# The image mask of an attention kernel moves from a matmul of its own into two rows of the query and key operands

## The edit

The two tiles `mask_q` and `mask_k`, their zeroing and filling on VectorE, and the mask matmul are taken out. The query and key operands get rows 96 and 97, which hold the mask; they are filled once, at the start, by two DMAs on ScalarE's queue from the same array in HBM. Of the keys' rows there are 2 x 192 pieces of 32 floats, of the queries' rows 2 x 8 pieces of 128 floats. The evictions that fill the operands write rows 0 to 95 as before. A score stage waits for the two DMAs and for the keys.

```diff
-        msk = sb("msk", [2, P + H * QT])
-        mask_q = sb("mask_q", [FC, P], BF16)
-        mask_k = sb("mask_k", [FC, H * QT], BF16)
...
-        qT, kT = (qk[0:FC, i * NC_ * TG * P:(i + 1) * NC_ * TG * P].rearrange("p (c n) -> p c n", c=NC_) for i in range(2))
+        qT, kT = (qk[0:FC + 2, i * NC_ * TG * P:(i + 1) * NC_ * TG * P].rearrange("p (c n) -> p c n", c=NC_) for i in range(2))
...
-        kbd = big[0:FC].rearrange("p (c h n) -> p c h n", c=NC_, h=HC)
+        kbd = big[0:FC + 2].rearrange("p (c h n) -> p c h n", c=NC_, h=HC)
...
         @block.scalar
         def _(act):
-            act.dma_start(msk[:], masks).then_inc(s_masks, 16)
             act.dma_start(wheads[:], w_qkv1).then_inc(s_wheads, 16)
             act.dma_start(wqkv1[FC:FC + 1], b_qkv1).then_inc(s_wq1, 16)
+            act.dma_start(qT[FC:FC + 2].rearrange("p c (t q) -> p (c t) q", q=P),
+                          masks[:, 0:P].unsqueeze(1).broadcast_to([2, NC_ * TG, P])).then_inc(s_mask_rows, 16)
+            act.dma_start(kbd[FC:FC + 2].rearrange("p c h (g k) -> p (c h g) k", k=QT),
+                          masks[:, P:P + QT].unsqueeze(1).broadcast_to([2, NC_ * HC * TG * 4, QT])).then_inc(s_mask_rows, 16)
...
-            s0.done(nc.vector.memset(mask_q[:], 0.0))
-            s0.done(nc.vector.memset(mask_k[:], 0.0))
...
-            dve.wait_ge(s_masks, 16)
-            s0.done(nc.vector.tensor_copy(mask_q[0:2], msk[:, 0:P]))
-            s0.done(nc.vector.tensor_copy(mask_k[0:2], msk[:, P:]))
...
             def scores(a, t, g):
 
+                pe.wait_ge(s_mask_rows, 32)
                 pe.wait_ge(S["kbd"], nth(f"qk{a}", t, g))
-                mm(bank(t)[:, 0:H * QT], mask_q[:], mask_k[:], start=True, stop=False, skip_group_check=True)
                 for c in range(NC_):
                     for q in range(4):
                         tok = slice(t * P + q * QT, t * P + (q + 1) * QT)
                         ins = mm(bank(t)[q * QT:(q + 1) * QT, c * HC * QT:(c + 1) * HC * QT], qT[:, c, tok],
-                                 kbd[:, c, :, tok], start=False, stop=(c == NC_ - 1), skip_group_check=True)
+                                 kbd[:, c, :, tok], start=True, stop=True, skip_group_check=True)
                 ins.then_inc(S["score"], 1)
```

More of the change, by code:

```diff
@@ L242, in sems @@
             return [sem(n) for n in names.split()]
-        s_const, s_masks, s_ln_gb = sems("s_const s_masks s_ln_gb")
+        s_const, s_mask_rows, s_ln_gb = sems("s_const s_mask_rows s_ln_gb")
         s_wtok, s_wtok_rest, s_wheads, s_wq1, s_wlater, s_wmoe = sems("s_wtok s_wtok_rest s_wheads s_wq1 s_wlater s_wmoe")
@@ L486, in take_qk @@
                 act.wait_ge(S["k_mm"], n)
-                nc.scalar.activation(kT[:, :, tokens(t)], chunks_of(bank(t)), ACT.Copy).then_inc(S["k_ev"], 1)
+                nc.scalar.activation(kT[0:FC, :, tokens(t)], chunks_of(bank(t)), ACT.Copy).then_inc(S["k_ev"], 1)
                 for h in range(HC - ACT_HEADS, HC):
-                    nc.scalar.activation(kbd[:, :, h, tokens(t)], chunks_of(bank(t)), ACT.Copy, scale=hmask[0:FC, h:h + 1])
+                    nc.scalar.activation(kbd[0:FC, :, h, tokens(t)], chunks_of(bank(t)), ACT.Copy, scale=hmask[0:FC, h:h + 1])
                 act.wait_ge(S["q_mm"], n)
-                nc.scalar.activation(qT[:, :, tokens(t)], chunks_of(bank(t, True)), ACT.Copy).then_inc(S["q_ev"], 1)
+                nc.scalar.activation(qT[0:FC, :, tokens(t)], chunks_of(bank(t, True)), ACT.Copy).then_inc(S["q_ev"], 1)
             def take_v(a, t, g):
@@ L621, in keys @@
                 for h in range(HC - ACT_HEADS):
-                    ins = nc.vector.tensor_scalar(kbd[:, :, h, tokens(t)], kT[:, :, tokens(t)], hmask[0:FC, h:h + 1],
+                    ins = nc.vector.tensor_scalar(kbd[0:FC, :, h, tokens(t)], kT[0:FC, :, tokens(t)], hmask[0:FC, h:h + 1],
                                                   None, ALU.mult)
```

## What the kernel has to compute

```python
h = tok(x, W)                                             # (64, 16, 192)
h = layernorm(h + attn(h))                                # first attention, 12 heads of 16
# inside the ffn: layernorm, second attention, layernorm, top-2 of 8 experts
scores = einsum('bihd,bjhd->bhij', q, k) / scale          # per image b
p = softmax(scores, axis=-1)
attn = einsum('bhij,bjhd->bihd', p, v)
```

## Where the time went without the edit

| what | value |
|---|---|
| median of 3 runs | 290.12 us |
| the profiled execution, its own time | 290.62 us |
| span of the profiled execution | 288.8 us |
| TensorE matmuls busy | 234.4 us (81%) |
| VectorE busy | 157.6 us (55%) |
| ScalarE busy | 158.2 us (55%) |
| GpSimd busy | 86.7 us (30%) |
| chain that ended last: TensorE, VectorE, ScalarE | 49%, 26%, 8% |
| chain that ended last: DMA | 5% |

### Its profile

How to read it: one execution, slowest core, us unless ns; L and a number is a source line. 1 busy time by engine, 2 the same in 40 slices (tenths; PEclk the granted TensorE clock), 3 DMA queues, 4 the chain that set the end, 5 groups by cost and what they waited for, 6 DMA issues and landing times.

```text
span 288.8 us, 7042 instructions
## 1 busy us (share of the span) xinstructions
PE 234.4 (81%) x2192; PEld 203.7 (71%) x2193; DVE 157.6 (55%) x593; ACT 158.2 (55%) x511; POOL 86.7 (30%) x101
## 2 busy tenths in 40 slices
PE   8997898696699789887635699999999999999300
PEld 8974587474697558666424499999999999999200
DVE  4388888858509888887866023324333342432244
ACT  1478677634327866783430376566666656664004
POOL 5000370014650027101465004334242433424413
PEclk9999999959589999997955599999999999999855
DMA  7899999999990000000041203231323323231373
GB/s 238 247 332 329 336 353 252 233 237 230 236 297 3 0 0 0 0 0 0 3 164 61 61 0 52 37 57 28 57 43 43 52 33 57 33 53 19 39 218 109
DMA packets 30828, 32.80 MB, mean 114 GB/s; under 512 B 3207, under 2 KB 27001, under 8 KB 30812
## 3 DMA queue, kind: packets, MB, share of 16 engines
q1 hardware_dynamic: 25526, 27.80, 35.3%
q0 software_dynamic: 4080, 3.97, 9.3%
q10 hardware_dynamic: 1206, 0.83, 0.9%
HBM read 18.95 MB, written 13.64 MB: 113 GB/s over the span
## 4 chain that ended last, share of the span: by engine, by line
PE 49%; DVE 26%; ACT 8%; issue 6%; DMA 5%; POOL 4%; SPq 1%; ACTq 0%; DVEq 0%; POOLq 0%
PE ps L1019 17%; PE ps L1007 11%; DVE sb_big L630 8%; PE ps L1011 7%; PE ps L873 4%; DVE sb_big L622 4%; PE ps L954 3%; POOL rows_in L429 2%; DVE sb_mx L636 2%; DVE sb_sc L638 2%; DMA sb_xin<-patches 2%; PE ps L878 1%; ACT sb_qk L487 1%; ACT sb_big L490 1%; POOL sb_rstd L403 1%
## 5 line engine op out<-in xcount | busy, mean ns | idle before, releaser
L453 POOL DMA_INDIRECT acc<-sb_xin,sb_tok_g x23 | 36.1, 1571 | 78.4 <-DVE sb_xin L799 78.4
L550 ACT ACTIVATE sb_big<-ps,sb_b1s 128x128 f32<-128x128 f32 x138 | 38.1, 375 | 27.2 <-PE ps L1011 27.2
L1019 PE MATMUL ps<-sb_w2s,sb_big 128*128 x276 | 50.8, 334 | 0.0
L1019 PEld LDWEIGHTS ps<-sb_w2s,sb_big 128*128 128x128 f32 x276 | 44.2, 190 | 2.7
L403 POOL TENSOR_TENSOR sb_rstd<-sb_ve,sb_minus_half 128x2 f32<-128x2 f32 (+1 forms) x16 | 10.4, 649 | 93.7 <-DVE sb_ve L662 93.7
L1007 PE MATMUL ps<-sb_qk,sb_big 128*128 128x128 f32 x276 | 36.0, 282 | 0.4 <-ACT sb_qk L542 0.4
L1007 PEld LDWEIGHTS ps<-sb_qk,sb_big 128*128 128x128 f32 x276 | 33.9, 198 | 0.9 <-issue 0.9
L794 DVE TENSOR_SCALAR sb_tok_g<-sb_qk,sb_cst 128x1 int32 x23 | 4.9, 214 | 51.9 <-PE ps L1019 51.9
L786 DVE COPY sb_big<-sb_w1s 128x1152 f32 x23 | 18.0, 781 | 22.6 <-issue 12.8
L622 DVE TENSOR_SCALAR sb_big<-sb_qk,sb_cst 96x256 f32<-96x256 f32 x64 | 18.2, 345 | 19.4 <-ACT sb_qk L487 19.3
L630 DVE COPY sb_big<-ps 32x48 f32<-32x48 f32 x128 | 26.6, 208 | 2.1
(11 more groups left out here) (144 smaller groups left out, 389.2 us busy)
## 6 DMA issues: line engine op xcount, KB each, us to landing
rows_in<-sb_empty SPq DMA_DIRECT2D x8, 832.0 KB, 10.7
sb_w2s<-w SPq DMA_DIRECT2D x8, 576.0 KB, 14.4
sb_qk<-rows_in SPq DMA_DIRECT2D x23, 104.0 KB, 1.9
sb_xin<-patches SPq DMA_DIRECT2D x6, 384.0 KB, 5.5
sb_w1s<-w SPq DMA_DIRECT2D x8, 288.0 KB, 13.4
sb_w1s<-w SPq DMA_DIRECT2D x24, 96.0 KB, 14.0
acc<-sb_empty SPq DMA_DIRECT2D x1, 1152.0 KB, 8.4
sb_xin<-patches SPq DMA_DIRECT2D x4, 192.0 KB, 4.9
```

The source lines that it names most:

```text
L453: nc.gpsimd.indirect_dma_start(out=acc, out_offset=bass.IndirectOffsetOnAxis(ap=tok_g[:, b], axis=0), in_=yb[:, b], in_offset=None, comput ...
L550: ins = nc.scalar.activation(hid[:, b, m], up_bank(b, m), ACT.Gelu, bias=b1s[:, bass.ds(e, 1), m:m + 1].rearrange("p o n -> p (o n)"))
L1019: ins = mm(ps[:, 6 + b, 0:D], hid[:, b, m], w2s[:, bass.ds(e, 1), m].rearrange("p o n -> p (o n)"), start=(m == 0), stop=(m == MH - 1))
```

## Measured

New time over old: 1.0198, so slower.

The kernel after the change takes 296.1 us, the median of 4 runs (294.83 to 296.59), where the kernel before takes 290.02 us beside it (4 runs). The ratio is 1.0198, 95% interval 1.0166 to 1.023: the change makes the kernel slower by about 6 us. The profiled execution took 296.0 us; its span is 294.2 us against 288.8 us before.

What follows compares the result with a forecast made beforehand. The prediction took the attention passes' chain of waits to run mostly through VectorE. From 290.1 us it took 0.4 for the mask matmul and added 0.3 for delayed patches: about 290.0 us, 288.7 to 291.3 us 8 times in 10.

Steps and rivals of the forecast that it cites:

- the hold-up of the patches: At the second tile's patch load, on the chain: about 400 small packets on ScalarE's queue delay it 0.3 us, at most 0.7.
- The clock: TensorE, with less to do, falls to the lower clock sooner; no term in the sum, named only for a slower outcome.
- the slow side: Strongest way to a slower kernel: patches held up the full 0.7 us plus an earlier lower clock, together about 291.4 us.
- The gain of the mask matmul: In the score stages: one matmul fewer each frees 5.8 us of TensorE over 16 stages, at most 0.4 us towards the end.
- The 0.36 us per stage: TensorE time returned per score stage, from mask matmul weights at 19.13 us to first score matmul weights at 19.49 us.
- 98 rows in place of 96: In the score matmuls: they keep their columns, so the two added rows should cost nothing.
- The rows in time: Mask rows filled at the start should have landed before the first score stage, at 15.6 us.

## Review

### Why the prediction was wrong

It forecast 290.0 us, within 0.2% of the kernel before, with a range up to 291.3 us, and the kernel took 296.1 us.

The main cause of the slowdown is the two DMAs that fill the mask rows, issued at 1.7 to 2.3 us while the first patches load. In the trace of the kernel after, the DMA rate between 4.4 and 6 us is 103 GB/s where it was 320, and the weights for the second half of the first tile's patches are loaded from 8.87 us on where it was 6.43 us: 2.44 us. By then TensorE has waited 3.2 us, and it is granted 0.50 of its clock, 1.2 GHz in place of 2.4. From there the 18 embedding matmuls of the first two tiles take 6.07 us where they took 3.60 us, a wait included: 2.47 us. Together, 4.91 us, this is the 4.92 us by which the first score maxima, which VectorE takes and which set the pace of the passes, are late, and that offset stays to the last ones (4.94 us). The start differs between executions: the first maxima came at 18.97 us before, and at 23.89, 21.19 and 23.98 us in three executions of the kernel after. With the two DMAs moved behind the loads, and all else of the change kept, the kernel takes 0.9992 of the time before (0.9946 to 1.0038); in its trace the first maxima came at 19.90 us. Added alone to the kernel before, with the mask matmul and 96 rows kept, they cost 1.28% (0.49% to 2.06%), or about 1% against all executions of the kernel before on that chip; their trace is of the fastest execution, 290.98 us, and has the first maxima at 20.46 us.

- **The step that failed** is the hold-up of the patches, put at 0.3 us and at most 0.7 us from the engine time of 400 packets at 28 ns each. It measured 2.4 us against the trace before, and 1.5 us against the trace with the DMAs moved behind the loads, where the patches came 0.9 us later than before without any mask rows ahead of them. The packets took less engine time than assumed, about 4.6 us in all against 11 us, which is 0.29 us over 16 engines. What the prediction put at nothing is what they do to the other queue: between 4.4 and 6 us a packet of the loads took 0.18 us in place of 0.077 us, and 90 started where 330 had. With one DMA for each row the loads were held up too, but there the engines stood partly idle, 0.38 busy between 6 and 7 us. Engine time of the added packets divided by 16 was the wrong measure for the delay.
- **The clock** stood at nothing in the sum and was named only on the slow side, 291.4 us in all, as a fall because TensorE has less to do. It fell while TensorE waited for the patches, and cost about 2.5 us of the delay, 6.07 us for the 18 matmuls in place of 3.60 us. In another execution of the same kernel the waits were 1.73 and 0.76 us, the clock held at 1.00, and the first maxima came 2.7 us earlier; in a third they were 1.97 and 1.42 us, and the clock was at 0.50 from 8 to 14 us. What decides between the two is not shown. The Trainium skill, "TensorE: Matmul & The Clock Gate", in its Part 1 on the clock gate, gives the two levels 1.2 and 2.4 GHz, the lower one after idling, and says that the number of matmuls at the lower one varies between runs of one kernel; the traces agree, with 18 matmuls at about 0.337 us in one execution and none in another.
- **The gain of the mask matmul** was right in its kind: none of it was on the chain, at most 0.4 us was counted, and 0.0 us came, 110.77 us from the first to the last maxima before and 110.79 us after. Within each of the two passes it is 37.4 to 37.5 us before and after, and also in the traces with the DMAs added alone and with the DMAs moved. The 0.36 us per stage that TensorE was to get back was too high. From the value matmuls' first weights to the score matmuls' first weights it is 0.83 us before (18.66 to 19.49 us) and 0.67 us after (23.41 to 24.08 us), so 0.16 us in the stage looked at.
- **98 rows in place of 96** cost nothing, as forecast: the 16 score matmuls of a stage take 0.86 us in both traces.
- **The rows in time**: as forecast, they had landed before the first score stage; TensorE does not wait there.

What stays open is how a DMA of 48 KB holds up the patches. In 32 large pieces in place of 384 it still cost 1.1% (0.43% to 1.77%), and one DMA for each row, with the same pieces, cost 1.1% too (0.51% to 1.68%) and only moved the dip to the second tile's patches. After the change SyncE had issued the patch loads as early as before (by 4.46 against 4.43 us), so they were held up behind the issue. The Trainium skill, "DMA: Bandwidth & Descriptors", in the section on why a DMA increments its semaphore by 16, states that the slowest dimension larger than one sets how many engines a DMA uses, so that two rows would mean two engines. No view here shows which engine a packet ran on, and with the rows cut apart the time did not return to that of before, so this is at most a part of it. Whether the transfers are held up where their packets are made up or elsewhere was not tried.

### What to carry to other kernels

Setup that is taken off a compute engine and given to the DMA queues was not free here, because it ran beside the first loads. Look in the windows at the DMA share and rate of the stretch in which it will run, and put it behind the loads that the first matmuls wait for. Price a transfer that collides by the delay it causes to the load on the chain, and add what the resulting wait does to TensorE's clock, which here doubled the delay in one execution and added nothing in another. A share of busy engines does not show a hold-up by itself; divide it by the packets, too. A matmul that is not on the chain of waits gives nothing when it goes, here over 16 stages.

### What the runs showed of the hardware

While 48 KB of mask rows were under way, the transfers of the core fell from 320 to 103 GB/s. The engines were as busy as before over 2 to 6 us (0.94 against 0.95), but the packets of the loads took 0.18 us each in place of 0.077 us. With one DMA for each row the rate fell to 54 GB/s at a share of 0.38.

One kernel, the kernel after, ran in 290.66 to 297.3 us on one chip. Two of its executions, 296.0 and 290.66 us, differ in the clock at the start and, less expectedly, at the end of the first pass. There the kernel before works at 0.50 from 58 to 64 us, and the faster execution of the kernel after at 0.60, 0.55 and 1.00 from 60 to 66 us. That execution was 2.22 us late at its first maxima and only 0.23 us late at the first ones of the second pass (92.50 against 92.27 us). In the slower execution the same place was 4.93 us late, as its start was. A delay at the start is thus given back in some executions and not in others; what decides it was not tried.
